# Leaf numbers of the sorted projection read by SP four at a time

**Trace summary.** One profiled execution on the slowest core, in us unless ns is written; L12 is line 12 of the kernel. 1 busy time (PEld: TensorE's weight loads), 2 busy tenths in 40 slices (PEclk: granted clock), 3 DMA queues, 4 the chain that ended last, 5 costly groups with the idle time before them and its releaser, 6 DMA issues. The chain is left out here.

```text
span 3575.3 us, 56030 instructions
## 1 busy us (share of the span) xinstructions
PE 3081.5 (86%) x21058; PEld 1893.4 (53%) x21058; DVE 2089.2 (58%) x3115; ACT 1762.3 (49%) x3413; POOL 864.1 (24%) x1448
## 2 busy tenths in 40 slices
PE   7377679999698999999999999999678377679999
PEld 6256468888343333333333333333347256468888
DVE  3222245554347899999999999995243222245544
ACT  1133233333121788888888888888341133233333
POOL 5630132100013122222222222211025730232100
PEclk9988889999795899999999999999885688789999
DMA  7487621110557255544444455430331587521100
GB/s 256 156 255 206 179 62 52 46 30 18 170 215 93 37 61 63 60 55 57 55 56 55 60 61 61 54 49 9 106 111 33 183 251 209 164 59 50 44 27 21
DMA packets 498903, 338.91 MB, mean 95 GB/s; under 512 B 174334, under 2 KB 473373, under 8 KB 498639
## 3 DMA queue, kind: packets, MB, share of 16 engines
q1 hardware_dynamic: 464718, 251.45, 33.7%
q0 software_dynamic: 33920, 83.93, 7.4%
HBM read 207.93 MB, written 130.97 MB: 95 GB/s over the span
## 5 line engine op out<-in xcount | busy, mean ns | idle before, releaser
L1350 DVE TENSOR_REDUCE mx_ha<-s_ps_ha 128x2 f32<-128x1024 f32 x1024 | 1242.5, 1222 | 114.0 <-PE s_ps_ha L1257 109.1
L1415 ACT ACTIVATE probs_ha<-s_ps_ha 128x512 f32<-128x512 f32 x2048 | 1109.0, 595 | 224.3 <-PE s_ps_ha L1268 91.7
L1257 PE MATMUL s_ps_ha<-ks_ha,qs_ha 48*128 48x512 f32 x2048 | 764.5, 457 | 19.2 <-DMA ks_ha<-parts_d 13.6
L1268 PE MATMUL s_ps_ha<-qs_ha,ks_ha 50*128 50x512 f32 x2048 | 754.4, 448 | 0.9 <-ACT probs_ha L1415 0.2
L1279 PE MATMUL o_ps_ha<-probs_ha,vs_ha 128*32 128x256 f32 (+1 forms) x7936 | 652.9, 401 | 21.5 <-DVE oT_ha L1377 21.5
L1257 PEld LDWEIGHTS s_ps_ha<-ks_ha,qs_ha 48*128 48x128 f32 x2048 | 315.9, 191 | 456.2 <-DVE mx_ha L1350 358.5
L394 DVE COPY y_p<-y_ps_p 128x256 f32<-128x256 f32 x282 | 116.7, 424 | 506.0 <-PE y_ps_p L491 353.6
L609 POOL DMA_INDIRECT rows_a<-ys_d,slots x192 | 181.8, 947 | 952.3 <-PE turn_ps_a L623 500.3
L635 PE MATMUL s_ps_a<-kT_a,qT_a 128*128 128x512 f32 x1536 | 398.2, 407 | 2.0 <-DVE kT_a L704 2.0
L668 PE MATMUL o_ps_a<-v_a,probsT_a 128*128 128x512 f32 x1024 | 377.5, 408 | 0.0
L1279 PEld LDWEIGHTS o_ps_ha<-probs_ha,vs_ha 128*32 128x32 f32 x7936 | 157.0, 108 | 383.7 <-issue 182.5
(11 more groups left out here) (178 smaller groups left out, 3533.7 us busy)
## 6 DMA issues: line engine op xcount, KB each, us to landing
xs_p<-xs_d SPq DMA_DIRECT2D x66, 512.0 KB, 4.1
ys_d<-y_p SPq DMA_DIRECT2D x66, 512.0 KB, 3.2
qs_ha<-parts_d SPq DMA_DIRECT2D x192, 128.0 KB, 6.2
ks_ha<-parts_d SPq DMA_DIRECT2D x192, 128.0 KB, 6.9
wa_p<-in_wa SPq DMA_DIRECT2D x282, 65.5 KB
wb_p<-in_wb SPq DMA_DIRECT2D x282, 65.0 KB
parts_d<-parts_hp POOLq DMA_DIRECT2D x32, 512.0 KB, 3.4
xs_d<-y_p SPq DMA_DIRECT2D x15, 1024.0 KB, 11.1
```

What stands on the lines that cost most here:

```text
L1257: nc.tensor.matmul(s1_ps[:, e % BANKS, :], qs[0:QKROWS, n % SLOTS, c, :], ks[0:QKROWS, n % SLOTS, g * 4:(g + 1) * 4, :].rearrange("p c t - ...
L1268: nc.tensor.matmul(out, ks[LOW:LOW + KR, n % SLOTS, c, :], qs[LOW:LOW + KR, n % SLOTS, g * 4:(g + 1) * 4, :].rearrange("p c t -> p (c t)") ...
L1350: nc.vector.reduce_max(mx[:, at:at + 2], s1_ps[:, e % BANKS:e % BANKS + 2, :], AX_X).then_inc(s1_free, 1)
L1415: nc.scalar.activation(probs[:, (n + c) % (LATE + 1), g * 512:(g + 1) * 512], s2_ps[:, turn % TURNS, :], ACT.Exp).then_inc(s2_free, 1)
```

**Timings so far.**

| what | before |
|---|---|
| time, median of 3 | 3581.78 us (3581.53 to 3588.36) |
| profiled execution: time | 3577.02 us |
| profiled execution: span | 3575.3 us |
| granted TensorE clock, mean over the span | 0.913 |
| TensorE busy, whole span | 3081.5 us (86%) |
| weight loads `wa` issued by SP | 282, the first at 103.9 us, the last at 3088.3 us |
| SP at L203 for `y_made` (by TensorE L491) | 28.0 us in 55 waits |
| SP at L211 for the copies of VectorE | 13.6 us in 18 waits |
| TensorE's products of L483: idle before them with no releaser shown ("issue") | 106.5 us |

**Computes.**

```python
def _fff(x, node_w, node_b, w1, b1, w2, b2):
    cur = jnp.zeros((N,), jnp.int32)
    for _ in range(DEPTH):                                  # DEPTH = 4
        score = jnp.einsum('nd,nd->n', xf, node_w[cur]) + node_b[cur]
        cur = 2 * cur + 1 + (score >= 0).astype(jnp.int32)
    leaf = cur - N_NODES                                    # one of 16 leaves per token
    hidden = relu(x @ w1[leaf] + b1[leaf])                  # 256 -> 64
    return hidden @ w2[leaf] + b2[leaf]                     # 64 -> 256

x = x + 0.5 * _L0_ffn_ref(_layernorm(x), ...)   # q, k, v by _fff, then softmax attention
x = x + _L0_attn_ref(_layernorm(x), ...)        # 16-head block
x = x + 0.5 * _L0_ffn_ref(_layernorm(x), ...)   # as the first line
```

**Patch.** SP reads four leaf numbers into four registers with one register load, before every fourth tile of a projection, and the three tiles behind it take theirs from the registers. The read stands ahead of the wait for `y_made` and no longer behind it. The table of leaf numbers is made 48 entries long instead of 47, so that the last group of four is full; the tables it is computed from grow with it.

```diff
+SEGS = -(-SEG // GROUP) * GROUP        # 48; SEG = 47, GROUP = 4
...
-            def load_weights(n, leaf):
+            def load_weights(n, leaves):
                 f, j, _ = place(n)
                 if j == 0:
                     sp.wait_ge(owner_step, 4 * (n // SEG + 1))
+                if j % GROUP == 0:
+                    sp.reg_load(leaves, leaf_of[0:1, f, j:j + GROUP])
+                at = sp.snap(leaves[j % GROUP], min_val=0, max_val=LEAVES - 1)
                 if n >= WB:
                     sp.wait_ge(y_made, n - WB + 1)
-                sp.reg_load(leaf, leaf_of[0:1, f, j:j + 1])
-                at = sp.snap(leaf, min_val=0, max_val=LEAVES - 1)
                 sp.dma_start(wa[:, n % WB], w["wa"][f][bass.ds(at, 1)]...)
                 sp.dma_start(wb[:, n % WB], w["wb"][f][bass.ds(at, 1)]...)
...
-            with sp.register() as leaf:
+            with ExitStack() as held:
+                leaves = [held.enter_context(sp.register(f"leaf{k}_{tag}")) for k in range(GROUP)]
...
-        marks = sb("marks", [1, SEG, LEAVES])      # behind, owner, leaf_of likewise
+        marks = sb("marks", [1, SEGS, LEAVES])
```

More of the change, by code:

```diff
@@ L128, in fff_project @@
         start = sb("start", [P, GT])
-        behind = sb("behind", [1, SEG, LEAVES])
-        owner = sb("owner", [1, SEG])
-        leaf_of = sb("leaf_of", [1, FF, SEG], I32)
+        behind = sb("behind", [1, SEGS, LEAVES])
+        owner = sb("owner", [1, SEGS])
+        leaf_of = sb("leaf_of", [1, FF, SEGS], I32)
         xs = sb("xs", [P, XB, GROUP, D])
@@ L227, in _ @@
                         sp.dma_start(dst, y[:, :, :, :].rearrange("p k s d -> p (k s) d")[:, 0:count]).then_inc(filled[f], 16)
-            with sp.register() as leaf:
+            with ExitStack() as held:
+                leaves = [held.enter_context(sp.register(f"leaf{k}_{tag}")) for k in range(GROUP)]
                 for n in range(WB - 1):
-                    load_weights(n, leaf)
+                    load_weights(n, leaves)
                 for g in range(XB):
@@ L234, in _ @@
                     if n + WB - 1 < NT:
-                        load_weights(n + WB - 1, leaf)
+                        load_weights(n + WB - 1, leaves)
                     if n in last_of and last_of[n] + XB < GROUPS:
@@ L353, in own_tiles @@
             def own_tiles(k, f):
-                past = ends[0:1, 0, f:f + 1, PAD:PAD + LEAVES].broadcast_to([1, SEG, LEAVES])
+                past = ends[0:1, 0, f:f + 1, PAD:PAD + LEAVES].broadcast_to([1, SEGS, LEAVES])
                 nc.vector.tensor_tensor(behind[:, :, :], marks[:, :, :], past, ALU.is_ge).then_inc(owner_step, 1)
@@ L1775, in arrays_of @@
     w["tri"] = np.triu(np.ones((P, P)), 1).astype(bf16)
-    w["marks"] = np.repeat(P * np.arange(SEG, dtype=np.float32)[None, :, None], LEAVES, 2)
+    w["marks"] = np.repeat(P * np.arange(SEGS, dtype=np.float32)[None, :, None], LEAVES, 2)
     w["ident"] = np.eye(P, dtype=np.float32)
```

**Predicted.** The prediction took SP's issue stream to bound the tile loops: 0.34 us less per tile over 282 tiles, at most 95 us, of which two thirds, 63 us, was taken. It forecast 3519 us, range 3480 to 3558 us.

**Effect.** Change in run time: -2.0%.

| | before | after |
|---|---|---|
| time, median of 8 runs each | 3581.66 us (3571.9 to 3588.36) | 3507.57 us (3497.03 to 3516.21) |
| ratio, 95% interval | | 0.9797 (0.9779 to 0.9815) |
| span of the profiled execution | 3575.3 us | 3514.7 us |
| first to last `wa` issue, p1 | 311.5 us | 275.0 us |
| first to last `wa` issue, p2 | 312.1 us | 279.9 us |

The kernel is 74.1 us faster. The two tile loops account for 36.5 + 32.2 = 68.7 us of it in the two traces. The profiled execution of the changed kernel (3516.36 us) was slower than all of the eight behind the median; the stages outside the loops took 8 us longer in it than in the profile before, so the spans differ by 60.6 us only.

The account below looks back on a forecast made before the run.

Parts of the forecast that it names:

- SP paces the loops: Tile loops: SP's issues follow almost without pause, 1.83 us per tile; SP waited for TensorE only 28.0 us in both loops.
- Four registers load in about the time of one: Register load in the tile loops: assumed one four-register load costs about one single load, so three of four loads go.
- strongest rival: Tile loops: four-register load costs about four single ones, reading ahead lengthens each group's first tile; about 3590 us, no separate chance.
- 0.34 us less per tile, 95 us at most: SP's tile loops: three of four loads at 0.45 us go, about 1.49 us per tile; at most 95 us over 282 tiles.
- About a third of the time gains nothing: Tile loops at low granted clock: TensorE itself needs 2.14 us per tile, so about a third of the time gains nothing.
- The stretch with the scatter gains little: Tile loops beside the scatter: DMA engines are already 0.94 busy, so a faster SP gains little there.
- the sum of 63 us: Both tile loops: the total gain expected, two thirds of the 95 us at most.
- the third that was struck off for clock and traffic: Tile loops: only two thirds of the 95 us was taken, because of low TensorE clock and busy DMA engines.

**Why the prediction was right, and which steps were not.**

**SP paces the loops: right, and shown.** The prediction said that the issues of SP (SyncE, which issues all loads and stores of the two tile loops), and not TensorE, set the tile's time, because SP hardly waited: 28.0 us in both loops. It waited still less: only 10.4 us of these, at the loops' starts, are pauses of SP in the trace. With the register load left out of 11 of 12 groups (so that most tiles used the wrong leaf's weights) the kernel was 113.5 us faster than before, against 74.1 us with the change; with four numbers loaded before every tile it was 173.8 us slower, while the loops grew by 173.0 us.

**The main cause: 210 of 282 register loads left SP's stream.** A load took 0.476 us by the median of the trace; the prediction had estimated 0.45 us from two gaps (0.68 us with a load in it, 0.19 us without). All loads together took 142.7 us before and 48.7 after, 94 us less, and the two loops became 68.7 us shorter. Reading ahead of the wait, alone, made the kernel 15.6 us slower, so the gain is from the number of loads.

The Trainium skill, "DMA: Bandwidth & Descriptors", section "Latency and other measured facts", gives a `tensor_load` a floor of about 600 ns and says that the compiler unrolls it four times by default to amortize it. The register load stands in the trace under that name, and the trace does not agree with the floor: the median before was 476 ns, the shortest 427. That fewer loads pay, the measured 74.1 us show.

**Four registers load in about the time of one: right for this layout only, and by luck.** The prediction gave no reason for it; its strongest rival was that a load of four costs about four single ones. With four numbers loaded before every tile, loads that begin at a multiple of four entries took 525 ns by the median, against 498 for one number at the same place; those that begin in between took 1067, 1108 and 2037 ns, two to four single loads. The change padded the table's rows from 47 to 48 entries to fill the last group, and that also keeps every group of every projection on a multiple of four. In the changed kernel the load took 588 ns by the median, 0.11 us more than before; why is open.

**0.34 us less per tile, 95 us at most: near for the loads, but a term was not in the sum.** From the ninth tile of each loop on the loads took 86.9 us less, 0.33 us per tile. The read also went ahead of the wait, and with it came one more move per tile, which the prediction gave no cost, though the diff showed the moved lines. Alone it made each gap 0.05 us longer, 14 us in all. In the changed kernel the gaps before the `wa` issues (the load of a tile's first weights) shrank by 78.6 us, 8 less than the loads: in the trace the register moves and operations in these gaps took 5 us more, and the pauses between instructions 3 us more.

**About a third of the time gains nothing, because at the low clock TensorE needs 2.14 us per tile: wrong.** The pitch was right, 2.13 us after the change too, but it did not bind SP. Such a stretch lasted three tiles in the timeline shown, behind an idle time of TensorE of 3.23 us, and SP's pauses for TensorE behind the loops' starts were about 3 us in all after the change, and none before. And the clock was not fixed: over 250 to 350 us it was 0.85 before, 0.91 with the change, 0.95 with one load per projection, 0.65 with four numbers before every tile, while TensorE's idle time before the first product was 106.5, 77.6, 43.9 and 163.9 us in both loops. With a faster SP TensorE was idle less, and the clock was up for longer.

**The stretch with the scatter gains little, since the DMA engines are 0.94 busy there: wrong.** From the 21st to the 41st tile of the first loop, beside the scatter, 20 tiles took 42.4 us before and 35.1 after; the 20 from the 61st on, behind it, took 37.9 and 33.1. The share went to 0.99 and the tiles still came faster.

**What took back a part was not named:** the issues of `wa` and `wb` (the two weight loads of a tile) grew by 4.5 and 8.2 us. One kind of issue grew above all, the second behind each group's store: 0.49 us before, 0.83 after, by the median of the first loop. It ended 2.13 us after the start of the store's issue before and 2.07 after the change, so most of what the load had given up in front of it came back there; what holds it is open. 78.6 - 12.7, and 1.6 us of small things, is the 67.5 us that the loops lost from their ninth tile on.

So the sum of 63 us was near the measured 74.1 in part by luck: the price and the path were right, and the third that was struck off for clock and traffic, 32 us, stood in the place of another give-back, the 25 us by which the loops' 68.7 us fall short of the 94 us of the loads.

**What to carry to other kernels.**

An engine that only issues transfers can set the pace of a loop without showing as busy: read the gaps between its issues, and price each register instruction by a gap that has it and one that has not. Before striking off gain for a stretch where another engine is slow, see whether the engine that leads ever waits for it; here SP paused for TensorE 10.4 us in 623.6, all at the loops' starts, and the discount was wrong. Check a counted wait against the gap in the timeline: 53 of the 55 waits counted here were none. When numbers are loaded in groups, let each group begin at a multiple of its width, and look at what a moved read adds between the load and its use.

**What the hardware showed that was not expected.**

- With four 32-bit numbers loaded from SBUF before every tile, a register load took 525 ns by the median when it began at a multiple of four entries, and 1067, 1108 and 2037 ns when it began one, two and three entries behind it.
- The second issue behind a group's store, a `wb`, takes 0.8 us when SP is fast (0.83 with the change, 0.81 with one load per projection, 0.72 with 8 of its 65 rows), 0.49 before, and 0.37 in the kernel with four numbers before every tile, the same as its neighbours there. Where it is long, it ends 1.89 to 2.13 us after the start of the store's issue. What holds it is open.
- TensorE's granted clock moved with the pace of SP's issues, from 0.65 to 0.95 in the window from 250 to 350 us, with the same kind of product (156 to 256 records of it).
